# Minus maximum split and transposed on VectorE, six more score maxima and the output weights moved into phase one, int8 rounding and normalisation rearranged

## The diff under test

In phase two the minus maxima are split first and then transposed by VectorE in 32x32 squares, and four transfers bring them to the q rows; TensorE's transpose and the shared bank are gone. The maxima of head 0 and the six that head 1 has ahead of its turn all run in phase one, three slots to a step in the last four steps; head 0's rows of minus maximum, the split of the output weights and the load of ScalarE's exponential table do too. The projections of tile 11 move after those of tile 15, and phase one has 31 steps. The sum of residual and output bias moves from the end of phase one into heads 1 to 8. The reciprocals of the denominators go one to a pair over four pairs, not two to a pair over two. In both feed-forwards the rounded float32 is transposed itself and the rounding constant taken off in the copy out of PSUM, so one pass of ScalarE per tile goes and the transpose is in float32. The second normalisation moves from VectorE to ScalarE. At the start, tile 1 of x is loaded ahead of the constants, and the constants are waited for one step later.

```diff
-def quantise(act, g, xn, xq, sm, scale, rounded, t1, quantised):
+def quantise(act, g, xn, sm, scale, rounded):
     act.wait_ge(scale, N_SCALE * g + 5)
     act.activation(xn[:, g % 2, :], xn[:, g % 2, :], ACT.Identity, bias=ROUND,
                    scale=statistic(sm, g, 11)).then_inc(rounded, 1)
-    wait(act, t1, g - 1)
-    act.wait_ge(rounded, g + 1)
-    act.activation(xq[:, g % 2, :], xn[:, g % 2, :], ACT.Identity, bias=-ROUND).then_inc(quantised, 1)
-def transpose_xq(pe, g, xq, bank, id_bf, quantised, t1):
-    pe.wait_ge(quantised, g + 1)
...
+def transpose_rounded(pe, g, xn, bank, id_f, rounded, t1):
+    pe.wait_ge(rounded, g + 1)
     for c in range(KC):
-        mm = pe.transpose(bank[:, c * P:(c + 1) * P], xq[:, g % 2, c * P:(c + 1) * P], id_bf[:])
+        mm = pe.transpose(bank[:, c * P:(c + 1) * P], xn[:, g % 2, c * P:(c + 1) * P], id_f[:])
     mm.then_inc(t1, 1)
 def copy_xqT(act, g, bank, xqT, t1, ffn, xqT_done):
     wait(act, ffn, g - 1)
     act.wait_ge(t1, g + 1)
-    act.activation(xqT[:, g % 2], bank.rearrange("p (c q) -> p c q", c=KC),
-                   ACT.Copy).then_inc(xqT_done, 1)
+    act.activation(xqT[:, g % 2], bank.rearrange("p (c q) -> p c q", c=KC), ACT.Identity,
+                   bias=-ROUND).then_inc(xqT_done, 1)
...
+def split_and_turn_minus_max(dve, h, made, nm, m_parts, m_turned, split, row):
+    hi, lo = m_parts[:, 0:NQ].bitcast(F32R), m_parts[:, NQ:2 * NQ].bitcast(F32R)
+    dve.tensor_copy(hi, nm[:, h % 2, :]).then_inc(split, 1)
+    dve.wait_ge(split, N_SPLIT * made + 1)
+    dve.tensor_tensor(lo, nm[:, h % 2, :], hi, ALU.subtract).then_inc(split, 1)
+    wait(dve, row, 16 * N_ROWS * made)
+    dve.wait_ge(split, N_SPLIT * made + 2)
+    dve.transpose(m_turned[:], m_parts[:]).then_inc(split, 1)
+def load_rows_of_minus_max(sp, made, q_rows, m_turned, split, row):
+    sp.wait_ge(split, N_SPLIT * (made + 1))
+    rows = q_rows[ROWS:ROWS + 2, :].bitcast(F32).rearrange("n (r q) -> n r q", r=NQ)
+    for b in range(P // SQUARE):
+        part = slice(b * SQUARE, (b + 1) * SQUARE)
+        sp.dma_start(rows[:, :, part], m_turned[b * SQUARE:b * SQUARE + 2 * NQ, :]).then_inc(row, 16)
 def maximum(dve, h, r, scores, mx, used):
     dve.tensor_reduce(mx[:, h % 2, r // 2, r % 2:r % 2 + 1], scores, AX.XY, ALU.max).then_inc(used, 1)
...
+LATE_QK = N1 - 2
...
+    late = LATE_QK + LO + 2
     for g in range(N1):
         if has_qk(g):
-            lag = LO + TPC if g < OWN // P else LO + 2
-            steps.setdefault(g + lag, []).extend([(g, 0), (g, 1)])
+            at = late + 2 if g == LATE_QK - TPC + 1 else g + LO + TPC if g < N3 else g + LO + 2
+            steps.setdefault(at, []).extend([(g, 0), (g, 1)])
     for g in range(N1):
-        at = g + LO + 1 if g < N3 else N1 + LO - 2 + (g - N3) // 2 if g < N3 + 3 else LAST_K + g - N3 - 2
+        at = g + LO + 1 if g < N3 else g + LO + TPC + 1 if g < N3 + 3 else late + 3 + g - N3 - 3
         steps.setdefault(at, []).append((g, 2))
...
-    FIRST_IN_STEP = {STEPS - 1 - n: (SLOTS - 4 - 2 * n, SLOTS - 3 - 2 * n) for n in range(SLOTS // 2 - 1)}
-    FIRST_AT_END = (SLOTS - 2, SLOTS - 1)
+    LATE = LATE_QK + LO + 2
+    FIRST_IN_STEP = {LATE + n: (2 * n, 2 * n + 1) for n in range(NQ // 2)}
+    FIRST_IN_STEP.update({LATE + NQ // 2 + n: range(NQ + 3 * n, NQ + 3 * (n + 1)) for n in range(4)})
+    FIRST_AT_END = range(NQ + 12, SLOTS + AHEAD)
     HALF_LOADED = 16 * N_LOADS
     def scores_bank(n):
-        return p_f[:] if n % 2 == 0 else p_tq[:].rearrange("p b s e -> p b (s e)").bitcast(F32)
...
             if ROTATED[r] == N3 + TPC - 2:
                 stored(rotations_of(range(N3)))
-                sp.wait_ge(y_done, 2 * N1)
+                sp.wait_ge(y_done, N1)
                 load_q_rows(sp, d, 0, first_rows[0][0], rows_loaded[0])
                 load_k_rows(sp, d, 0, first_rows[0][1], rows_loaded[0], slice(0, OWN))
-                sp.dma_start(bo[:], d["bo"]).then_inc(wo_loaded, 16)
-            if ROTATED[r] == N1 - 2:
-                stored(rotations_of(range(N1 - 1)))
+                sp.dma_start(bo[:], d["bo"]).then_inc(bo_loaded, 16)
+            if ROTATED[r] == LATE_QK:
+                stored([n for n in range(r + 1) if ROTATED[n] in (LATE_QK - TPC, LATE_QK)])
                 load_k_rows(sp, d, 0, first_rows[0][1], late_rows_loaded, slice(OWN, SEQ))
-        sp.wait_ge(unit, units_of_chunks(range(CHUNKS), (0, 1)))
-        load_rows(sp, d, 1, *first_rows[1], rows_loaded[1])
-        sp.dma_start(wo_raw[:], d["woT"].rearrange("(c p) n -> p c n", p=P)).then_inc(wo_loaded, 16)
+            if r == len(ROTATED) - 2:
+                sp.wait_ge(unit, units_of_chunks(range(CHUNKS), (0, 1)))
+                load_rows(sp, d, 1, *first_rows[1], rows_loaded[1])
+                sp.dma_start(wo_raw[:], d["woT"].rearrange("(c p) n -> p c n", p=P)).then_inc(wo_loaded, 16)
+        load_rows_of_minus_max(sp, 0, first_rows[0][0], m_turned, m_split, m_row)
         for b in range(2):
...
         def first_maximum(n):
             dve.wait_ge(a_done, n + 1)
-            maximum(dve, 0, FIRST_SLOTS[n], scores_bank(n), mx, a_used)
+            h, slot = (0, FIRST_SLOTS[n]) if n < SLOTS else (1, n - SLOTS)
+            maximum(dve, h, slot, scores_bank(n), mx, a_used)
+            if n == SLOTS - 1:
+                dve.wait_ge(a_used, SLOTS)
+                dve.tensor_reduce(nm[:, 0, :], mx[:, 0], AX.X, ALU.max, negate=True).then_inc(nm_done, 1)
+                dve.wait_ge(root_ready, 2)
+                dve.wait_ge(nm_done, 1)
+                split_and_turn_minus_max(dve, 0, 0, nm, m_parts, m_turned, m_split, m_row)
         for t in range(STEPS):
...
-                dve.wait_ge(y_done, 2 * gy + 1)
-                dve.tensor_scalar(y[:], x_of(gy), statistic(sm, gy, 22), statistic(sm, gy, 24),
-                                  ALU.subtract, ALU.mult).then_inc(y_done, 1)
+                dve.wait_ge(y_scaled, 2 * gy + 1)
+                dve.tensor_scalar(statistic(sm, gy, 25), statistic(sm, gy, 22), statistic(sm, gy, 24), -1.0,
+                                  ALU.mult, ALU.mult).then_inc(y_scaled, 1)
             for g, n in units:
                 if n == 1:
...
+            if t == 1:
+                dve.wait_ge(small_loaded, 16 * 2)
+                dve.tensor_scalar(hb[:], hb[:], 0.5, None, ALU.mult).then_inc(ready, 1)
                 dve.wait_ge(ffn_loaded, 16 * 2)
                 dve.tensor_copy(wf[:], w_int).then_inc(ready, 1)
             for n in FIRST_IN_STEP.get(t, ()):
                 first_maximum(n)
...
+        act.wait_ge(root_ready, 2)
+        act.activation(statistic(sm, STATS - 1, 30), statistic(sm, STATS - 1, 31), ACT.Sqrt).then_inc(root_ready, 1)
         for t in range(STEPS + 1):
...
+            g = tile(t, Y)
+            if g is not None:
+                wait(act, t2, g)
+                act.wait_ge(y_scaled, 2 * g + 2)
+                act.activation(y[:], x_of(g), ACT.Identity, bias=statistic(sm, g, 25),
+                               scale=statistic(sm, g, 24)).then_inc(y_done, 1)
             g = tile(t, YT)
             if g is not None:
                 m, cols = g // TPC, slice(g % TPC * P, (g % TPC + 1) * P)
...
+        act.wait_ge(roped, 2 * len(ROTATED))
+        act.wait_ge(wo_loaded, 16)
+        act.activation(wo_hi[:], wo_raw[:], ACT.Copy).then_inc(wo_hi_done, 1)
+        act.activation(statistic(sm, STATS - 1, 30), statistic(sm, STATS - 1, 31), ACT.Exp).then_inc(exp_table, 1)
     @block.gpsimd
...
         pool.wait_ge(rope_lo, len(ROTATED))
         for h in range(2):
             set_k_ones(pool, first_rows[h][1], k_ones)
+        for b in range(2):
+            pool.wait_ge(rl_stored[b], 16 * ((len(ROTATED) + 1 - b) // 2))
+        pool.wait_ge(wo_hi_done, 1)
         pool.wait_ge(k_ones, 2)
-        pool.wait_ge(wo_loaded, 16)
-        for g in range(N3):
-            pool.tensor_tensor(x1_all[:, g, :], x1_all[:, g, :], bo[:], ALU.add).then_inc(x1o_done, 1)
+        pool.tensor_tensor(wo_lo[:], wo_raw[:], wo_hi[:], ALU.subtract).then_inc(wo_split, 1)
+        pool.wait_ge(wo_split, 1)
     @block.tensor
...
                 pe.wait_ge(xqT_done, N1)
             if n == SLOTS // 2:
                 pe.wait_ge(late_rows_loaded, 16 * N_LOADS // 2)
+            if n == SLOTS:
+                pe.wait_ge(rows_loaded[1], 16 * N_LOADS)
             wait(pe, a_used, n - 1)
-            max_scores(pe, FIRST_SLOTS[n], scores_bank(n), *first_rows[0], a_done)
+            h, slot = (0, FIRST_SLOTS[n]) if n < SLOTS else (1, n - SLOTS)
+            max_scores(pe, slot, scores_bank(n), *first_rows[h], a_done)
         def project(g, n):
...
-    INVERT_PAIRS, PIECES = (3, 4), 4
+    TILE_SUM_PAIR, SUM_PAIR, COPY_PAIR = 1, 2, 3
+    INVERT_PAIRS = (3, 4, 5, 6)
+    PIECES = len(INVERT_PAIRS)
     E_BANKS = 3
-    FREED_BY_SPLIT = 2 * TURN_PAIR - (NT - AHEAD) + 2
...
     rows = list(first_rows) + [(T(f"q_rows{u}", [P, OWN], F32R)[:], T(f"k_rows{u}", [P, SEQ], F32R)[:])
```

(127 more changed lines are left out.)

49 lines of the change are left out of this document (16 added, 33 removed).

## The program it belongs to

```python
x = x + 0.5 * ffn(layernorm(x))      # x: (4, 2048, 512); rows quantised to int8, weight int8
x = x + attention(layernorm(x))      # 16 heads of 32, rotary embedding
x = x + 0.5 * ffn(layernorm(x))      # the same feed-forward weights

def ffn(x2d):                        # 512 -> 512
    x_scale = max(max(abs(x2d), axis=-1), 1e-6) / 127
    x_q = clip(round(x2d / x_scale), -128, 127)
    return (x_q @ weight_q.T) * x_scale * weight_scale + bias

def attention(x):
    q, k, v = heads(x @ Wq.T + bq), heads(x @ Wk.T + bk), heads(x @ Wv.T + bv)
    q, k = rope(q), rope(k)
    return merge(softmax(q @ k.T / sqrt(32)) @ v) @ Wo.T + bo
```

## The kernel as it stood

| what | us |
|---|---|
| time, median of 3 runs | 711.33 (710.59 to 711.8) |
| profiled execution, time | 712.2 |
| its span on the slowest core, core 4 | 710.7 (cores 706.5 to 710.7) |
| PE, POOL, DVE, ACT busy | 641.8 (90%), 524.3 (74%), 516.1 (73%), 377.2 (53%) |
| x_quantised (L100), phase one, ACT | 16 of 0.631 |
| x_normed (L455), phase one, DVE | 8 of 1.370 and 8 of 0.851 |
| transpose of minus_max (L922), PE | 16 of 0.273 (median) |
| POOL, exp_sums (L898) | 120 of 2.385 and 30 of 2.384, idle 58.5 before them |
| x plus output bias (L547), POOL | 8 in 9.99 |
| four bf16 transposes (L106) at 16.95 us, PE | 0.58 |
| wo_hi (L836) with its table load, ACT; wo_lo (L875), POOL | 1.91 and 1.28; 4.53 |
| value products of one tile (L578) and two score slots, last steps | 3.28 and 1.26 |
| a maximum (L183), DVE | 1.22 |

### One profiled run, no edit

The page is one execution under the profiler, slowest core; times in us unless marked ns, Lnnn a source line. Parts: engine busy times, 40 slices in busy tenths (PEclk is TensorE's granted clock), DMA queues, the critical chain, the costliest instruction groups (busy, mean ns, idle before and its releaser), DMA issues. The chain is left out here.

```text
span 710.7 us, 15569 instructions; the slowest of 8 cores (706.5 to 710.7 us)
## 1 busy us (share of the span) xinstructions
PE 641.8 (90%) x4687; PEld 397.3 (56%) x4696; DVE 516.1 (73%) x734; ACT 377.2 (53%) x707; POOL 524.3 (74%) x279
## 2 busy tenths in 40 slices
PE   0589999899799999999999999999999999999874
PEld 0257776678555655655555556556555555555641
DVE  3998789857767687687686776876876868547675
ACT  2663334211036665666666666666666667765333
POOL 1984778855779779788797797797987977921245
PEclk9999999999959999999999999999999999999875
DMA  8900224462660212303303213023032000000011
GB/s 240 307 20 0 100 104 151 167 216 89 184 160 6 67 29 49 75 2 76 75 4 75 47 31 75 8 70 75 3 76 68 10 8 11 1 9 10 0 46 74
DMA packets 23696, 50.11 MB, mean 71 GB/s; under 512 B 4064, under 2 KB 6880, under 8 KB 22176
## 3 DMA queue, kind: packets, MB, share of 16 engines
q1 hardware_dynamic: 23616, 49.11, 24.6%
HBM read 31.79 MB, written 14.68 MB: 65 GB/s over the span
## 5 line engine op out<-in xcount | busy, mean ns | idle before, releaser
L183 DVE TENSOR_REDUCE maxima<-banks 128x1 f32<-128x1024 f32 x240 | 282.7, 1210 | 108.0 <-PE banks L172 107.7
L864 ACT ACTIVATE p_exponentials<-banks 128x512 f32<-128x512 f32 x512 | 277.5, 595 | 148.2 <-PE banks L929 147.7
L898 POOL TENSOR_TENSOR p_exp_sums<-p_exp_sums,p_exponentials 128x1024 f32<-128x1024 f32 x120 | 281.7, 2385 | 1.6 <-ACT p_exponentials L864 0.9
L937 PE MATMUL banks<-p_exponentials,v 128*32 128x256 f32 x2048 | 137.7, 387 | 0.0
L898 POOL TENSOR_TENSOR p_exp_sums<-p_exponentials 128x1024 f32<-128x1024 f32 x30 | 70.8, 2384 | 56.9 <-ACT p_exponentials L864 56.9
L937 PEld LDWEIGHTS banks<-p_exponentials,v 128*32 128x32 f32 x2048 | 53.7, 109 | 68.2 <-issue 46.3
L929 PE MATMUL banks<-rows_of_head 98*128 98x512 f32 x256 | 89.0, 429 | 0.0
L929 PE MATMUL banks<-p_q_rows,p_k_rows 98*128 98x512 f32 x256 | 87.3, 422 | 1.8 <-ACT p_exponentials L864 1.8
L172 PE MATMUL banks<-p_k_rows,p_q_rows 96*128 96x512 f32 x256 | 72.1, 399 | 4.6 <-DVE p_minus_max_lo L776 4.6
L172 PE MATMUL banks<-rows_of_head 96*128 96x512 f32 x224 | 68.3, 424 | 5.4 <-DVE p_minus_max_lo L776 4.2
L929 PEld LDWEIGHTS banks<-p_q_rows,p_k_rows 98*128 98x128 f32 x256 | 43.2, 188 | 32.6 <-issue 27.4
(11 more groups left out here) (130 smaller groups left out, 815.8 us busy)
## 6 DMA issues: line engine op xcount, KB each, us to landing
p_k_rows<-scratch_k SPq DMA_DIRECT2D x24, 256.0 KB, 4.6
rows_of_head<-scratch_k SPq DMA_DIRECT2D x21, 256.0 KB, 4.4
scratch_k<-p_rotated_hi SPq DMA_DIRECT2D x8, 512.0 KB, 3.5
scratch_k<-p_rotated_then_lo SPq DMA_DIRECT2D x8, 512.0 KB, 3.4
p_cos_sin_cos<-in_rope SPq DMA_DIRECT2D x4, 768.0 KB, 9.2
rows_of_head<-scratch_q SPq DMA_DIRECT2D x24, 128.0 KB, 4.7
p_q_rows<-scratch_q SPq DMA_DIRECT2D x24, 128.0 KB, 4.8
x<-in_x SPq DMA_DIRECT2D x8, 256.0 KB, 12.1
```

What stands on the lines that cost most here:

```text
L183: dve.tensor_reduce(mx[:, h % 2, r // 2, r % 2:r % 2 + 1], scores, AX.XY, ALU.max).then_inc(used, 1)
L864: act.activation(ex[:, kt % RING, c * 512:(c + 1) * 512], p_b[:, half % E_BANKS, :], ACT.Exp, scale=SCALE).then_inc(exp_done, 1)
L898: pool.tensor_tensor(dst, first, ex[:, k % RING, :], ALU.add).then_inc(added, 1)
L937: mm = pe.matmul(p_o[c * HD:(c + 1) * HD, :], v_all[:, kt, h * HD:(h + 1) * HD], ex[:, kt % RING, c * QC:(c + 1) * QC], start=(kt == 0), s ...
```

## Timing with the edit

The edit cost 23.2% of the run time.

The changed kernel takes 877.28 us (median of 4 runs), the kernel before 710.96: a ratio of 1.2317, 95% interval 1.2278 to 1.2356. One of the four, 901.94 us, was in the slower state in which one die has a lower clock (0.81 to 0.84 against 0.87 to 0.88), and the ratio is taken from fast runs alone. The profiled execution took 873.39 us, with spans of 869.5 to 871.5 us on the eight cores, so all of them are slower alike. The forecast was 686 us.

The account below looks back on a forecast made before the run. TensorE was taken to bound phase two, busy 366.4 of 375 us. The terms 12 + 10 + 6 - 3 + 1 = 26 us, from 711.3, gave 685; the forecast was 686 us, between 677 and 697.

Parts of the forecast that it names:

- 26 us of savings: Whole kernel: 12 phase two, 10 boundary, 6 less 3 phase one, 1 phase three, taken from 711.3 us.
- VectorE has some 100 us free there for its own transposes: Phase two, 265 to 640 us: VectorE's free time was to hold the transposes taken from TensorE.
- 1.38 us, as the cost of the instruction: Phase one: VectorE, full between 30 and 45 us, loses 1.38 us per tile over some five steps it bounds.
- The strongest case against: Phase two: rows in four small transfers per head stall each by 1.5 us; with float32 transposes about 715 us; slower 0.03.
- Phase two, 12 us: Phase two: the low-part wait and 15 transposes leave TensorE's path, 12 us gained; bias sums fit in GpSimd's idle time.
- the wait for the low part: Phase two: TensorE's next scores wait for minus maximum's low part in the shared bank; 8.7 us in 15 heads removed.
- 15 transposes on TensorE: Phase two: 15 transposes of 0.27 us, all on the path, go from TensorE; 4 us.
- 6 us gained and 3 lost in phase one: Phase one: less VectorE work, a start wait and a table load give 6 us; float32 transposes cost some 3.
- 10 gained at the boundary: Between phases one and two: 5 us for the waits and 5 for a clock that falls less.
- 5 us of waits: Boundary: TensorE's waits between phase one's last unwaiting scores and the attention's first, and slots paced by maxima, give 5 us.
- The clock fell for less long: Boundary: TensorE's clock, at 0.50 for about 20 us, falls less; 5 us gained.
- the 1 to 2 us forecast: Phase three: each tile's cycle loses 0.63 us of ScalarE and gains 0.5 of transpose; 1 to 2 us saved.

## Review

### Why the prediction was wrong

**What was missed, and the main cause.** The forecast was 686 us, from 26 us of savings; the kernel took 877.28 where it had taken 710.96. The step that failed is "VectorE has some 100 us free there for its own transposes": the split on VectorE was taken to fit into free time and to delay nobody. The copy of 128x8 minus maxima from SBUF to SBUF, 0.17 us when GpSimd is idle, waits in each head until GpSimd's row of adds ends: 8.6 us on average, 138.2 us in 16 copies. Behind it stand the maxima that free the score banks, so TensorE waited 124.4 us for them, and its granted clock fell from 1.00 to 0.83 between 265 and 640 us. Three measurements show that the copy's wait is the cause. The kernel before with that one copy added, its result unused, and nothing else took 896.45 us. The changed kernel with one pause in GpSimd's adds, and no other edit, took 706.4 us, its copies 0.17 us (median). With copy and subtraction both made of reductions it took 709.36 us. With the copy alone replaced by a reduction it took 876.45 us: the subtraction, with two operands in SBUF, then waited instead, 8.8 us (median) for 0.17.

**How the loss is made up.** Of the 160.8 us by which the span grew, phase two has 166.7, from the first exponential to the last, and the other parts are shorter. In phase two TensorE is without work for 122.7 us more, and busy for 43.9 us more with 18 matmuls fewer, at a mean clock of 0.85 where it was 0.99. So about three quarters of the loss are the waits themselves, and a quarter is the lower clock that came with them.

**Why the old form was safe.** The old split also had a copy and a subtraction on VectorE, but both took the minus maxima from PSUM: 0.27 and 0.28 us, beside the same adds and never longer in 16 of each. Moving the split ahead of the transpose moved its inputs to SBUF. The prediction gave the new place of the operands no price.

**The trace before showed the wait already.** The normalisation of 128x512 on VectorE, a tensor_scalar from SBUF to SBUF, took from 0.53 to 2.51 us in phase one for the same work, while the statistics of a tile of that size kept to 0.65 to 0.70 us. The prediction took one of these lengths, 1.38 us, as the cost of the instruction. From the timeline of the kernel before (start, length):

```profile
43.34 2.74 POOL L536 TENSOR_TENSOR wqk_lo<-v,wqk_hi 128x512 fp32r<-128x512 f32 x2
43.89 1.06 DVE L455 TENSOR_SCALAR p_x_normed<-x,p_statistics 128x512 f32<-128x512 f32 x1
```

```profile
129.22 2.37 POOL L526 TENSOR_TENSOR p_rotated_then_lo<-p_rotated_then_lo,p_rotated_hi 128x1024 f32<-128x1024 f32 x1
129.36 2.51 DVE L455 TENSOR_SCALAR p_x_normed<-x_other_half,p_statistics 128x512 f32<-128x512 f32 x1
```

Nine of the sixteen took 0.75 us or more. Each of the nine began while GpSimd ran an instruction and ended 0.28 us after that instruction (131.87 against 131.59 us for the last line). The other seven took 0.53 to 0.55 us, six of them with GpSimd idle. No run tried it by an edit, but the ends leave little else. Here the wait lasted for one instruction of GpSimd only.

**The strongest case against was named wrongly.** It was late rows, from four small transfers per head, at 715 us. TensorE waited for these transfers once, 6.7 us, and not at all in the kernel with the pause. The way to a slower kernel was VectorE's wait for GpSimd, which had no place in the sum or among the chances.

**Phase two, 12 us, was mis-sized even without that wait.** From the first exponential to the last the kernel before takes 450.0 us. With the pause in GpSimd's adds it takes 447.4, with the reductions 451.1. The forecast took 8.7 us for the wait for the low part and 4 us for 15 transposes on TensorE. The wait did vanish, but 7.0 and 11.1 us of waits for maxima came, as the reduction, the split and the transpose, about 1.0 us with the pause (from 414.55 to 415.51 us in one head), stand ahead of a maximum in VectorE's queue. And TensorE's busy time fell by 2 us, from 438.9 to 437.1 and 436.8, not by 4. Free time of VectorE was counted as a total; it was missing just there, where TensorE issues the next two slots.

**Phase one and the boundary came to 2.9 us, not 13.** The forecast was 6 us gained and 3 lost in phase one, and 10 gained at the boundary. With the pause the first exponential starts at 200.7 us, in the kernel before at 203.6. Up to the last normalisation of phase one the changed order is 6.3 us ahead (143.7 against 150.0); part of that lead is work that moved behind it. From there to the last value sum it takes 47.4 us instead of 38.1 and loses 9.3. TensorE has 20 matmuls more in this stretch, 10 of them the scores of five more slots, and is busy 5.7 us longer. The other 3.6 us, which the forecast had at nothing, are waits: three slots in a step are one too many for two banks, and TensorE waits three times 1.15 us for a maximum at the third, where it waited for nothing before.

From the last value sum to the first exponential it takes 9.6 us instead of 15.5 and gains 5.9, but its time without work fell only from 5.8 to 4.0 us, where 5 us of waits had been forecast to go; the rest is work that had been done earlier. The clock fell for less long, as forecast, but it fell: stretches of 5 us from 190 to 215 us had 0.82, 0.50, 0.50, 0.50 and 0.63 before, and 1.00, 0.53, 0.50, 0.60 and 1.00 with the pause. TensorE had been busy 3.33 of the 5 us ahead of this later fall, and was busy 2.66 of the 5 in which it came. What the shorter fall gave back was not separated.

**Right was the end.** From the last exponential on, the kernel with the pause takes 55.1 us and the kernel before 57.1, on the slowest core of each (medians of the eight cores 54.9 and 56.0), the 1 to 2 us forecast for the pass of ScalarE that went and the slower transpose (1.06 us for four in float32 against 0.58).

So without the shared wait, the whole change is worth 0.7% (706.4 us, ratio 0.9929, 0.9909 to 0.9948), and the 26 us of the sum were 5 to 6.

### What to carry to other kernels

When an operation moves to VectorE in a kernel where GpSimd works without pauses, ask first where its operands lie: a copy, or a two-operand instruction, with all inputs in SBUF may last as long as GpSimd's row of work, whatever its size (here 9 us for one of 0.17), while one that read PSUM (0.27 us) or a reduction (0.17 us) kept its length. If it must stay, give GpSimd a wait of its own at that place, or write it as a reduction. If the length of one instruction varies in a trace while its shape doesn't, compare its ends with those of GpSimd's instructions. And price a small instruction by who queues behind it, not by its length or by the engine's free time in total.

### What the hardware showed that had not been expected

- In phase two the wait is for GpSimd's whole row, across instructions. A copy began during an add of 2.38 us and ended only with the fourth or a later one (9.09 us, at most 13.10). In the kernel before with the copy added, it also waited for a multiplication directly behind the adds, 9.47 us in all. The Trainium skill, "SBUF — State Buffer", section "Who interferes with whom", has the one that starts first hold the ports for its instruction. By that rule, as an estimate, the copy would have had its turn after the add that was running, 2.38 us at most, and the measurement decides: it had none between adds without a pause. It had its turn, 0.03 us after an add, when GpSimd then paused.
- In phase one of the kernel before, the same kind of wait ended after one instruction. A normalisation of 128x512 that began at 43.89 us ended at 44.95, 0.28 us after the first of two GpSimd instructions without a gap between them, and the second took 1.47 us, where others of its kind took 1.27. That agrees with the rule named above. Why the copy of 128x8 did not get such a turn between the adds was not tried; size, type, operation and GpSimd's instructions all differ.
- TensorE's clock between 30 and 45 us differed from core to core in one execution of the same code. In the changed kernel four of the eight cores were granted 0.59 to 0.68 there, so for most of it 1.2 GHz, the lower of the two levels, and four 1.00, with TensorE busy 12.2 to 13.0 us of 15 on the first four and 12.8 to 13.1 on the others. In the kernel before all eight kept 1.00 (busy 11.0 to 12.6), and in the one with the reductions, whose code up to there is the changed kernel's, six of eight did. What set it off was not tried.
- The exponential's table was loaded twice by the changed kernel: at 183.98 us by the small exponential at the end of phase one, and again at 199.94 us, for 1.28 us, right ahead of the first real one, with no other instruction of ScalarE between. The early load saved nothing.
